# Attention outputs kept unturned: raw sums through DRAM, added up by DMA, instead of folds and transposes on TensorE

## The diff under test

`psO` is copied whole (128 x 512) to one of two buffers `oT`, and SyncE stores it to DRAM as it is, `o_dram[head, 128, 4096]`. The fold and the second copy are gone. Once per head GpSimd issues six DMAs that add partition groups 1, 2 and 3 onto group 0 in DRAM, 16 rows and one row at a time, in pieces of 2 KB, each group after the one before; in the order of GpSimd's work they stand after the head's second `side_sum`. During the last head SyncE loads the sums of the earlier heads as columns by tokens (`num`) and their denominators, VectorE takes reciprocals, and these go through DRAM to be broadcast to 16 rows each. The last head is summed in two halves. The output stage has no transposes: VectorE multiplies 512 tokens at a time, TensorE projects straight from `num`, and pairs of 128 tokens are added to `side` and stored, with tile 7 first. SyncE's order is rows of maxima, then loads, then the store.

```diff
 # stage_attend, SyncE
+                    def store(h, u):
+                        qt = QUADS[u][0]
+                        wait_apart(sp, "sp", o_copied, START + NCH * h + NCH - qt)
+                        sp.dma_start(o_dram[bass.ds(h, 1), :, qt * CH:(qt + 1) * CH].rearrange("h p s -> (h p) s"),
+                                     oT[qt % 2][:]).then_inc(o_stored[qt % 2], 16)
                     def step(h, j, i, last=False):
-                        for part in range(4):
-                            if part == 0:
+                        for u in range(NQ):
+                            qt, b = QUADS[u]
+                            if u == TURN_EARLY + 1:
                                 negm(j, 2 * h + 1, late=False)
-                            if part == 2 and not (isinstance(h, int) and h == H - 1):
+                            if u == TURN_LATE and not (last and h == H - 1):
                                 negm(1 - j, 2 * h + 2, late=True)
-                            if not last:
-                                done = max(u for u in range(NQ) if QUADS[u][0] == 6 - 2 * part)
-                                wait_apart(sp, "sp", pv_done, START + NQ * h + done + 1 + CREDIT)
-                                load(h + 2, j, slice((3 - part) * 2 * CH, (4 - part) * 2 * CH), loaded[j])
+                            if qt % 2 == 0 and b == qt and not last:
+                                wait_apart(sp, "sp", pv_done, START + NQ * h + u + 1 + CREDIT)
+                                load(h + 2, j, slice(qt * CH, (qt + 2) * CH), loaded[j])
+                            if ends_tile(u):
+                                store(h, u)
+                            if last and h == H - 1:
+                                outputs_of(u)
...
 # GpSimd
                         side_sum(2 * h)
-                        side_sum(2 * h + 1)
                         if not last:
                             pool.wait_ge(pv_done, START + NQ * h + NQ + CREDIT)
                             pool.tensor_copy(vh[j][:, :, 0:VW], v_all[:, bass.ds(h + 2, 1)]...).then_inc(v_ready, 1)
+                        side_sum(2 * h + 1)
+                        if last and h == H - 1:
+                            sum_groups(pool, o_stored, o_summed, h, 2, slice(S // 2, S))
+                        else:
+                            sum_groups(pool, o_stored, o_summed, h, 4, slice(0, S))
...
 # ScalarE
                     def o_copy(h, u):
                         act.wait_ge(pv_done, START + NQ * h + u + 1 + CREDIT)
-                        act.wait_ge(o_turned, START + q)
-                        act.copy(oT[:], psO[:]).then_inc(o_copied, 1)
-                    def o_keep(h, u):
-                        act.wait_ge(o_turned, START + NCH * h + NCH - qt)
-                        act.copy(attn[...], psO[:, 0:P]...).then_inc(o_kept, 1)
+                        act.wait_ge(o_stored[qt % 2], START + 16 * (NCH // 2 * h + (NCH - 1 - qt) // 2))
+                        act.copy(oT[qt % 2][:], psO[:]).then_inc(o_copied, 1)
...
 # TensorE
                         if b == 0:
-                            pe.wait_ge(o_kept, START + NCH * h + NCH - 1 - qt)
+                            pe.wait_ge(o_copied, START + NCH * h + NCH - 1 - qt)
-                    def turn(h, u):
-                        pe.wait_ge(o_copied, START + NCH * h + NCH - QUADS[u][0])
-                        for b in range(4):
-                            ins = pe.matmul(psO[:, 32 * b:32 * b + 32], oT[:, b * P:(b + 1) * P], con("fold"), start=True, stop=True)
-                        ins.then_inc(o_turned, 1)
...
+        def sum_groups(pool, o_stored, o_summed, h, tiles, cols):
+            for q in range(2):
+                wait_apart(pool, "pool", o_stored[q], START + 16 * (NCH // 2 * h + tiles))
+            for g in (1, 2, 3):
+                for first, end in ((0, HD), (HD, VW)):
+                    pool.dma_start(o_dram[bass.ds(h, 1), first:end, cols]...,
+                                   o_dram[bass.ds(h, 1), 32 * g + first:32 * g + end, cols]...,
+                                   accum_op=ALU.add, max_dma_last_dim=SUM_BYTES).then_inc(o_summed, 16)
+                wait_apart(pool, "pool", o_summed, SUMS * h + (SUMS if cols.stop < S else 0) + 32 * g)
...
 # stage_output
+ GpSimd:  sum_groups(pool, o_stored, o_summed, H - 1, 4, slice(0, S // 2))
+ ScalarE: wait o_summed; last_den; load_num(H - 1, first half of the tokens)
+          wait den_turned; last_rden (to DRAM); wait rden_stored; load_rden (broadcast)
+ VectorE: norm(c): num[:, :, cols] * rden[:, :, cols], 512 tokens
+                   for c < 4 only after the loads of the last head's first half
+ TensorE: for n, (c, p) in enumerate(PAIRS_OUT):      # c = 7 down to 0, p = 0, 1
+              wait normed
+              for b in range(2):
+                  for k in range(KD):
+                      pe.matmul(psP[:, n % 4, b * D:(b + 1) * D], num[:, k, at:at + P], wp[:, k, :], ...)
+ VectorE: res[n % 4] = psP[:, n % 4] + side[two blocks]; SyncE stores 256 rows
- all of stage, turn (transposes), ScalarE's aT copies and project by 128 tokens
```

More of the change, by code:

```diff
@@ L99, in const_layout @@
     for name, width in (("ident", P), ("tri", P), ("mult", 3 * NT), ("eid", E), ("grid", JG),
-                        ("block", NB), ("fold", 32), ("tok", NT), ("scan", TOPK * E * NT)):
+                        ("block", NB), ("tok", NT), ("scan", TOPK * E * NT)):
         at[name] = (cols, width)
@@ L116, in const_array @@
     put("ident", np.eye(P))
-    put("fold", (r[:, None] % 32 == np.arange(32)[None, :]) & (np.arange(32)[None, :] < VW))
     put("tri", r[:, None] < r[None, :])
@@ L176, in build @@
         y_dram = nc.dram_tensor("y_scratch", [NB * P, D], F32, kind="Internal").ap()
+        rden_dram = nc.dram_tensor("rden_scratch", [H, S], F32, kind="Internal").ap()
+        o_dram = nc.dram_tensor("o_scratch", [H, P, S], F32, kind="Internal").ap()
         cst = sb("cst", [P, CW])
@@ L205, in build @@
         expert_of = sb("expert_of", [P, NB], I32)
-        passed = {name: sem(f"passed_{name}") for name in ("sp", "pool", "dve")}
+        passed = {name: sem(f"passed_{name}") for name in ("sp", "pool", "dve", "act")}
         def wait_apart(eng, name, semaphore, value):
@@ L859, in _, with stage_attend @@
                     second(NB - 1, NI, 0)
-        def stage_attend(attn, side):
+        def stage_attend(num, rden, den_last, side, o_stored, o_summed, raw_loaded):
             scope = ExitStack()
@@ L868, in stage_attend @@
                 probs = [sb(f"probs{j}", [P, 4, CH], scope=scope) for j in range(2)]
-                oT = sb("oT", [P, CH], scope=scope)
+                oT = [sb(f"oT{q}", [P, CH], scope=scope) for q in range(2)]
                 mxp = sb("mxp", [P, NT, NCH], scope=scope)
@@ L881, in stage_attend @@
                 s_ready, exp_done, pv_done = sem("s_ready"), sem("exp_done"), sem("pv_done")
-                o_copied, o_turned, o_kept = sem("o_copied"), sem("o_turned"), sem("o_kept")
+                o_copied = sem("o_copied")
                 m_ready, m_done, m_chain = sem("m_ready"), sem("m_done"), sem("m_chain")
                 negm_copied, negm_loaded = sem("negm_copied"), sem("negm_loaded")
+                den_loaded, den_turned, rden_stored = sem("den_loaded"), sem("den_turned"), sem("rden_stored")
+                den_rows = sb("den_rows", [NCH * (H - 1), CH], scope=scope)
                 yg = [sb(f"yg{k}", [P, D], scope=scope) for k in range(TOPK)]
@@ new lines, in step, with outputs_of @@
+                            if ends_tile(u):
+                                store(h, u)
+                            if last and h == H - 1:
+                                outputs_of(u)
+                    def outputs_of(u):
+                        if u == 8:
+                            sp.wait_ge(v_ready, START + H)
+                            wait_apart(sp, "sp", o_summed, SUMS * (H - 1))
+                            sp.dma_start(den_rows[0:NCH * (H - 1), :], o_dram[0:H - 1, HD, :].rearrange("h (c s) -> h c s", c=NCH)).then_inc(den_loaded, 16)
+                        if u == 11:
+                            sp.wait_ge(den_turned, START + 1)
+                            sp.dma_start(rden_dram[0:H - 1, :].rearrange("h (c s) -> h c s", c=NCH), den_rows[0:NCH * (H - 1), :]).then_inc(rden_stored, 16)
+                        if u == 13:
+                            sp.wait_ge(rden_stored, START + 16)
+                        if 15 <= u < 15 + 2 * NCH and u % 2 == 1:
+                            c = NCH - 1 - (u - 15) // 2
+                            load_num(sp, num, 0, H - 1, slice(c * CH, (c + 1) * CH), raw_loaded)
+                            load_rden(sp, rden, 0, H - 1, slice(c * CH, (c + 1) * CH), raw_loaded)
+                        if u == 30:
+                            wait_apart(sp, "sp", o_summed, SUMS * H)
+                            last_den(sp, den_last, 0, den_loaded)
```

(147 more changed lines are left out.)

## What the kernel has to compute

```python
xn = layernorm(x)                                   # 4096 x 256
qkv = xn @ c_attn_w + c_attn_b                      # 16 heads of 16
scores = q @ k.T / sqrt(16); masked causally        # 4096 x 4096 per head
attn = softmax(scores) * mult, divided by its sum for heads 0 to 2
out = (attn @ v) as 4096 x 256 @ c_proj_w + c_proj_b
x = x + out + experts(xn)                           # experts: top 2 of 8
```

## Baseline

| | before |
|---|---|
| median of 3 runs | 2469.16 us |
| profiled execution: its own time | 2476.07 us |
| profiled execution: span | 2474.4 us |
| TensorE matmul busy, of the span | 2231.2 us (90%) |
| VectorE busy | 1568.0 us (63%) |
| ScalarE busy | 1368.2 us (55%) |
| GpSimd busy | 486.4 us (20%) |
| DMA, mean over the span | 41 GB/s |

### One profiled run, no edit

The page is one execution under the profiler, slowest core; times in us unless marked ns, Lnnn a source line. Parts: engine busy times, 40 slices in busy tenths (PEclk is TensorE's granted clock), DMA queues, the critical chain, the costliest instruction groups (busy, mean ns, idle before and its releaser), DMA issues. The chain is left out here.

```text
span 2474.4 us, 56285 instructions
## 1 busy us (share of the span) xinstructions
PE 2231.2 (90%) x16851; PEld 1208.6 (49%) x16852; DVE 1568.0 (63%) x2931; ACT 1368.2 (55%) x2707; POOL 486.4 (20%) x644
## 2 busy tenths in 40 slices
PE   6565999999985999999999999999999999999997
PEld 5224999999971233433434333343343343443335
DVE  6522222222215998897897987988889789788604
ACT  1241111111110377786786776777778677678772
POOL 1372222232224002102022020120220211204000
PEclk9787999999995699998998998999999999999989
DMA  8693111111112001101001011010110110101002
GB/s 314 106 124 66 34 38 34 38 34 38 35 29 64 1 14 34 32 17 28 25 23 35 15 34 28 16 33 21 28 34 15 33 29 20 30 21 34 2 1 68
DMA packets 74412, 100.47 MB, mean 41 GB/s; under 512 B 16266, under 2 KB 54936, under 8 KB 73976
## 3 DMA queue, kind: packets, MB, share of 16 engines
q1 hardware_dynamic: 59880, 71.29, 11.6%
q0 software_dynamic: 10064, 21.94, 3.3%
q10 hardware_dynamic: 4224, 4.19, 0.5%
HBM read 70.70 MB, written 26.15 MB: 39 GB/s over the span
## 5 line engine op out<-in xcount | busy, mean ns | idle before, releaser
L1081 DVE TENSOR_REDUCE mxp<-psM 128x1 f32<-128x512 f32 (+2 forms) x2304 | 1316.4, 636 | 267.0 <-PE psM L1213 153.1
L1152 ACT ACTIVATE probs<-psS 128x512 f32<-128x512 f32 (+1 forms) x2192 | 1133.6, 592 | 326.4 <-PE psS L1233 304.4
L1233 PE MATMUL psS<-qa,ka 50*128 50x512 f16 (+3 forms) x2304 | 700.4, 374 | 45.4 <-ACT probs L1152 35.7
L1213 PE MATMUL psM<-ka,qa 48*128 48x512 f16 (+2 forms) x2304 | 677.8, 381 | 70.0 <-DMA ka<-qk_scratch 35.1
L1255 PE MATMUL psO<-probs,vh 128*32 128x512 f32 (+2 forms) x5056 | 598.6, 554 | 16.5 <-ACT attn L1165 15.6
L1213 PEld LDWEIGHTS psM<-ka,qa 48*128 48x128 f16 x2304 | 178.0, 94 | 589.1 <-DVE mxp L1081 452.8
L1233 PEld LDWEIGHTS psS<-qa,ka 50*128 50x128 f16 x2304 | 186.1, 94 | 208.4 <-ACT probs L1152 184.1
L822 PEld LDWEIGHTS psH<-xgT,w_now 128*128 128x128 f32 x2272 | 266.2, 193 | 3.6
L822 PE MATMUL psH<-xgT,w_now 128*128 128x128 f32 x2272 | 266.4, 276 | 0.0
L759 DVE COPY xgT<-psX 128x256 f32<-128x256 f32 x71 | 30.1, 424 | 351.2 <-PE psX L810 351.2
L1065 POOL COPY vh<-v_all 128x544 f32 x14 | 9.4, 669 | 1101.7 <-PE psO L1255 1101.7
(11 more groups left out here) (145 smaller groups left out, 1363.9 us busy)
## 6 DMA issues: line engine op xcount, KB each, us to landing
w_sb<-w SPq DMA_DIRECT2D x16, 1024.0 KB, 10.0
y_scratch<-wv SPq DMA_DIRECT2D x71, 128.0 KB, 1.7
qa<-qk_scratch SPq DMA_DIRECT2D x116, 64.0 KB
ka<-qk_scratch SPq DMA_DIRECT2D x116, 64.0 KB
w_sb<-x SPq DMA_DIRECT2D x8, 512.0 KB, 4.9
xn_scratch<-w_sb ACTq DMA_DIRECT2D x8, 512.0 KB, 5.2
qk_scratch<-s_st SPq DMA_DIRECT2D x16, 256.0 KB, 11.4
qk_scratch<-work SPq DMA_DIRECT2D x16, 256.0 KB, 10.2
```

The lines of the kernel that those rows point to most:

```text
L1081: dve.tensor_reduce(mxp[:, i, c:c + 1], psM[:, slot, 0:tile_width(tile)], AX, ALU.max).then_inc(m_done, 1)
L1152: act.activation(probs[u % 2][:, m, 0:w], psS[:, n % RING, 0:w], ACT.Exp).then_inc(exp_done, 1)
L1213: ins = pe.matmul(psM[:, slot, 0:w], qa[jg][rows, i * P:(i + 1) * P], ka[jg][rows, c * CH:c * CH + w], start=True, stop=not diagonal, tile ...
L1233: ins = pe.matmul(out_at[:, col:col + w], ka[j][rows, kb * P:(kb + 1) * P], qa[j][rows, (qt + 1) * CH - w:(qt + 1) * CH], start=True, stop ...
```

## On the chip

Change in run time: -2.8%.

| | before | after |
|---|---|---|
| median | 2468.29 us (4 runs) | 2400.35 us (4 runs, 2397.38 to 2403.86) |
| ratio | | 0.9718, 95% interval 0.9688 to 0.9748 |
| span of the profiled execution | 2474.4 us | 2399.6 us |
| one head in the steady stretch | 99.32 us | 94.15 us |
| first to last copy of `psO` to `oT` | 1557.5 us | 1492.1 us |

The kernel became 68 us faster. The profile of before lies about 8 us above its median, so differences between the two profiles come out a little larger. A head is measured by GpSimd's copy of V, which stands once at the end of each head: first and last start, divided by the 13 heads between. Before it is (2227.7 - 936.5) / 13.

What follows compares the result with a forecast made beforehand. TensorE was taken to bound the attention stage, until VectorE takes over. From 2469 us, 110 us for folds and their waits and 10 us at the end gave 2349, stated as 2355 us; range 2312 to 2420 us.

Steps and rivals of the forecast that it cites:

- TensorE's time under the folds: Attention stage: removing a fold per query tile, each holding TensorE 1.08 us, frees 138 us in all over 128 tiles.
- the share of the ceiling that comes back: Attention stage: 60% of 185 us, or 110 us, is gained, as two nearly even engines take turns and some waits were hidden.
- the ceiling: Attention stage: at most 185 us to gain, from 138 us of folds and about 47 us of waits around them.
- the waits for the copy: Attention stage: TensorE's two queues waited 23.1 us around folds for the copy, over 109 tiles; counted in the ceiling.
- the nearly even engine: Attention stage, 1000 to 2340 us: VectorE would have 1122 us of work against TensorE's 1139 us without folds.
- The output stage: End of the kernel: about 20 us of chain, then eight pairs at about 2 us; some 43 us instead of 53, 10 less.
- The way to the other side: Store waits behind SyncE's 32 loads per head, GpSimd's additions slow queues: 9 us lost a head, 2490 us; slower has chance 0.06.

## Afterwards

### Why the prediction was right in direction and too large in size

**The main cause of the 68 us is TensorE's time under the folds, as predicted.** With the fold products alone put back into the changed kernel, their result thrown away and no keep behind them, it took 2457.16 us: 57 us more than the changed kernel, and still 13.5 us less than before on the same chip. So 54 to 57 of the 68 us are the folds and their wait for the copy, which came back with them; the products themselves idled for that copy only 4.2 us in the whole kernel. The other 11 to 14 us are the shorter way from copy to next product, the second buffer and the output stage together. Of these the output stage gave about 7 us by the profiles. Before the change the products also waited for the keep, 12.5 us from 1000 to 2100 us, and that wait is gone.

**The step that failed is the share of the ceiling that comes back.** The prediction took 185 us as the most that folds and their waits could cost, and gave back 60% of it, 110 us, for a time of 2355 us in a range of 2312 to 2420; measured were 2400.35 us. From first to last copy of `psO` the attention stage fell by 65 us in one profile and 75 us in a second one: 35 to 40% of the ceiling. The difference between the two lies mostly in the last two heads, where the clock stood at half speed for 65 us in the first profile. A head of the steady stretch fell from 99.32 to 94.15 us, 5.2 us, where 110 us asked for 6.9. Put back, a fold that is busy for 1.15 us cost about 0.45 us.

The ceiling was also up to 27 us too high. It counted the waits for the copy, 23.1 us in 109 tiles (27 us in 128). Those are waits of TensorE's weight loads, under which earlier products still ran; the products themselves idled 0.9 us for the copy in the whole kernel. The fold's products in the kernel before, first on its page, then from 1000 to 2100 us:

```profile
L1264 PE MATMUL psO<-cst,oT 128*128 128x32 f32 x1024 | 143.8, 285 | 2.2 <-ACT oT L1159 0.9
```

```profile
L1264 PE MATMUL psO<-cst,oT 128*128 128x32 f32 x712 | 100.4, 286 | 0.7
```

**Why only that much came back: the rest of TensorE's stream became looser.** The 100.4 us are 9.1 us a head, out of 93.2 busy us. So everything else showed 84.2 us a head before; after the change the same products show 86.6 us, and TensorE's idle time rose from 6.1 to 7.5 us. Nearly 4 of the 9.1 us were taken up in this way, and 5.2 were left.

What grew in the idle time is the wait for ScalarE's exponentials. The products' own idling for them rose from 20.5 to 39.6 us in this stretch, 1.9 to 3.4 us a head, while for VectorE it was 4.7 and 5.2 us. The prediction named VectorE as the nearly even engine and was at most half right. With VectorE reading at most 256 of the 512 columns of each maxima tile, a head fell by 1.2 to 2.1 us only, and the products' idling for ScalarE grew to 74.9 us of 1100. With ScalarE's exponentials cut to 256 columns as well, a head fell to 85.9 us, although TensorE did the same products. ScalarE light alone was not run, so it is not shown that both have to be light.

So TensorE at 92 to 94% busy was not the floor that the prediction worked from. It subtracted the folds from TensorE's busy time and compared the rest with VectorE's, but busy time gives way too: the same products show as 86.6 us a head in the changed kernel, 84.5 with VectorE light and 81.3 with both light. A single product takes as long in each; what differs is how closely they overlap. These runs do not say how much of that is waiting for buffers and how much is interference at the shared buffers. The plan by which maxima tiles are spread over the quads (`spread()`) is the same in both kernels, so it was not made anew for a TensorE without folds; whether another one would be faster was not tried.

**The output stage: right sign, chain undersized.** Predicted were 43 us from the end of the attention stage on, where 53 stood before: 20 us for store, additions and denominators, and then eight pairs of 128 tokens at 2 us each. These terms make 36 us; the other 7 are not named. From the last copy on it became 48.3 us, against 55.1 before. The timeline of the changed kernel from 2370 us:

```profile
2372.02 0.69 DVE L1450 TENSOR_TENSOR res<-psP,side 128x512 f32<-128x512 f32 x1 [1.03 <-PE psP L1468]
2372.63 0.24 DVE L1455 RECIPROCAL den_last<-den_last 128x16 f32<-128x16 f32 x1
2372.90 0.37 ACTq L1390 DMA_DIRECT2D rden_scratch<-den_last  x1
2375.07 0.59 ACTq L1379 DMA_DIRECT2D rden<-rden_scratch  x1
2378.18 2.36 DVE L1440 TENSOR_TENSOR v_all<-v_all,rden 128x1024 f32<-128x1024 f32 x2 [5.32 <-DMA rden<-rden_scratch]
...
2379.46 0.80 PE L1468 MATMUL psP<-wp,v_all 128*128 128x256 f32 x1 [7.48 <-DVE v_all L1440]
```

The chain from the last copy at 2351.3 us to the last reciprocals' landing near 2378.1 us takes 27 us, not 20: each of the three additions took 4 to 5 us until the next step was issued, and VectorE took the last reciprocal behind the first eight pairs. TensorE stood idle for about 7.5 us between the two halves. The remaining eight pairs took 17 us, close to the 16 predicted, and the other 4 to 5 us went into the scaling before them and the last addition and store behind them.

**The way to the other side did not happen.** The prediction feared that ScalarE's copy waits for a buffer behind SyncE's loads, for 9 us a head. The wait exists, six times in the nearly twelve heads from 1000 to 2100 us and 18.9 us in all, under 2 us a head. It does not come from the size of the transfer: with 17 of 128 rows stored and no additions it was 23.5 us, and the kernel took 2393.84 us, the same within its interval. The order in which SyncE issues is the likely reason. SyncE's queue in the changed kernel, near 1020 us, shows the store issued only after four rows of maxima and eight loads:

```profile
1013.49 2.81 SPq L997 DMA_DIRECT2D qa<-mT  x4
1016.65 0.73 SPq L983 DMA_DIRECT2D qa<-qk_scratch  x1
...
1021.31 0.35 SPq L987 DMA_DIRECT2D ka<-qk_scratch  x1
1022.00 1.09 SPq L1010 DMA_DIRECT2D o_scratch<-oT  x2
```

The Trainium skill, page "DMA: Bandwidth & Descriptors", section "Issuing engines are not separate DMA queues", says that all issuers share the same 16 DMA engines and that issuing from several saves only the issuer's own time. The Trainium skill calls that time usually small relative to the transfer. Here one load took SyncE 0.34 to 0.73 us to issue, but the eight together 5.3 us, more than the 3.9 us in which a store lands (median), and the stores came behind them. Issuing the stores from another engine was not tried, so no run here shows what it would save. The Trainium skill, page "DMA: Bandwidth & Descriptors", section "SWDGE vs HWDGE vs iDMA", ties adding during a transfer to GpSimd. Here GpSimd issues the additions, and its busy time rose from 486.4 to 569.9 us; without additions and with small stores a head was no shorter (95.07 us), so they do not pace the steady stretch.

### What to carry to other kernels

When an engine is 94% busy but hands buffers to two others that are 84% and 76% busy, do not count its removed work as saved time: here 1.15 us of TensorE work was worth about 0.45 us. Subtracting from "busy" gave only an upper bound. Making each partner light by itself, and then both together, would show where the freed time goes; here VectorE alone and both were made light. Read waits from the queue that matters: a weight load may wait while products run, and then TensorE does not idle. Adding up by DMA in DRAM was a fair trade here, where DMA was little used (25 GB/s before). Its chain at the very end of the kernel, with the denominators, is long (27 us here) and wants other work beside it.

### What the runs showed of the hardware

- The same products showed 86.6 us of TensorE busy time a head with full partners and 81.3 us with light ones, at the same granted clock of 0.97 and with nearly the same duration of a single product (625 and 624 ns for the full products with V).
- DMA traffic rising from 25 to 59 GB/s beside attention cost nothing measurable: with it taken back to 31 GB/s the ratio was 0.9693 (0.9635 to 0.9751) instead of 0.9718 (0.9688 to 0.9748).
- In one execution the clock stayed at 1.2 GHz (granted 0.50) for 65 us of the last head, with TensorE busy for 16.61 of the 20 us before it fell. In a second execution of the same kernel, at 16.36 to 16.86 of 20 us, it stayed at 2.4 GHz there until 4 us before the last copy. What tips it was not found.
